# The bias row of a graph network as one fp32r matmul of two rows, and the weights of all layers loaded ahead of layer 0

**Profiler page.** How to read it: one execution, slowest core, us unless ns; L and a number is a source line. 1 busy time by engine, 2 the same in 40 slices (tenths; PEclk the granted TensorE clock), 3 DMA queues, 4 the chain that set the end, 5 groups by cost and what they waited for, 6 DMA issues and landing times.

```text
span 3793.8 us, 73413 instructions
## 1 busy us (share of the span) xinstructions
PE 3006.4 (79%) x9918; PEld 1716.5 (45%) x9919; DVE 2239.3 (59%) x5684; ACT 2397.9 (63%) x3266; POOL 2552.6 (67%) x2561
## 2 busy tenths in 40 slices
PE   1218898888888878887878888867888888888888
PEld 1214454545445444444444444434545455455454
DVE  7745565656555456666555555645556555655655
ACT  5626676666666556666666666645666666666665
POOL 7937777777777577766666666627766666666662
PEclk9999999999999989999999999988999999999999
DMA  3077777777777678776767677747776666766663
GB/s 121 0 257 229 233 237 234 232 237 233 237 233 235 190 225 240 236 213 208 219 212 226 211 219 213 215 135 221 228 207 198 200 201 201 210 194 204 204 201 110
DMA packets 357027, 783.25 MB, mean 206 GB/s; under 512 B 137423, under 2 KB 137552, under 8 KB 356260
## 3 DMA queue, kind: packets, MB, share of 16 engines
q0 software_dynamic: 199680, 654.47, 58.0%
q10 hardware_dynamic: 55808, 102.78, 7.7%
q1 hardware_dynamic: 100772, 19.61, 2.8%
HBM read 725.25 MB, written 51.38 MB: 205 GB/s over the span
## 4 chain that ended last, share of the span: by engine, by line
issue 27%; POOL 16%; DVE 13%; PE 11%; ACT 11%; ACTq 10%; DVEq 9%; DMA 3%; POOLq 0%
POOL rows L378 13%; ACT hi_ps L533 7%; DVE part_lo L781 6%; DVEq L785 4%; POOL rows L263 4%; ACTq L225 3%; PE agg_ps L923 3%; PE agg_ps L920 2%; DVE onehot L775 2%; ACT part_hi L530 2%; PE agg_ps L921 2%; PE prod_ps L868 2%; DMA rows<-table,src_slot 2%; DVE onehot_next L792 1%; PE prod_ps L872 1%
## 5 line engine op out<-in xcount | busy, mean ns | idle before, releaser
L378 POOL DMA_INDIRECT rows<-table,src_slot x2496 | 2370.6, 950 | 1161.8 <-issue 856.8
L533 ACT ACTIVATE hi_ps<-rows 128x512 fp32r<-128x512 f32 x1872 | 1070.7, 593 | 1064.9 <-DVE part_lo L781 404.8
L781 DVE TENSOR_TENSOR part_lo<-rows,hi_ps 128x512 fp32r<-128x512 f32 x1872 | 1225.7, 682 | 463.7 <-ACT hi_ps L533 435.8
L920 PE MATMUL agg_ps<-part_hi,onehot 128*128 128x512 f32 x1872 | 918.4, 491 | 552.3 <-DVE part_lo L781 551.8
L530 ACT ACTIVATE part_hi<-rows 128x1536 fp32r<-128x1536 f32 x624 | 916.7, 1469 | 0.0
L775 DVE TENSOR_SCALAR onehot<-window,dst_rel 128x128 fp32r<-128x128 bf16 x1872 | 440.0, 303 | 745.4 <-issue 694.7
L920 PEld LDWEIGHTS agg_ps<-part_hi,onehot 128*128 128x128 f32 x1872 | 380.2, 203 | 907.6 <-issue 844.3
L921 PE MATMUL agg_ps<-part_lo,onehot 128*128 128x512 f32 x1872 | 788.0, 421 | 0.0
L923 PE MATMUL agg_ps<-rows,whole_hot 128*128 128x512 f32 x1248 | 687.7, 634 | 0.0
L921 PEld LDWEIGHTS agg_ps<-part_lo,onehot 128*128 128x128 f32 x1872 | 384.5, 205 | 111.8 <-issue 49.1
L868 PE MATMUL prod_ps<-weight_a,aggT 128*128 128x512 f32 x784 | 362.4, 605 | 1.2 <-ACT aggT L423 1.2
(11 more groups left out here) (109 smaller groups left out, 1976.0 us busy)
## 6 DMA issues: line engine op xcount, KB each, us to landing
rows<-table,src_slot POOLq DMA_INDIRECT x2496, 3.8
mine<-table ACTq DMA_DIRECT2D x147, 256.0 KB, 4.4
table<-z ACTq DMA_DIRECT2D x98, 256.0 KB, 4.6
pair<-x_rows ACTq DMA_DIRECT2D x49, 256.0 KB, 4.9
y_rows<-z ACTq DMA_DIRECT2D x49, 256.0 KB
src_slot<-src_cols SPq DMA_DIRECT2D x632, 2.0 KB, 3.3
rows<-x_rows SPq DMA_DIRECT2D x3, 2048.0 KB, 17.7
table<-rows ACTq DMA_DIRECT2D x3, 2048.0 KB, 17.3
```

The costliest lines, as they stand in the source:

```text
L378: pool.indirect_dma_start(rows[:, s, c * D:(c + 1) * D], None, table[layer], bass.IndirectOffsetOnAxis(ap=src_slot[:, s, c:c + 1], axis=0))\
L533: act.activation(hi_ps[:, (s * PAIRED + c) % HI_BANKS, :], rows[:, s, c * D:(c + 1) * D], ACT.Copy).then_inc(hi_ps_made, 1)
L781: dve.tensor_tensor(part_lo[:, s % SPLIT, c * D:(c + 1) * D], rows[:, s, c * D:(c + 1) * D], hi_ps[:, (s * PAIRED + c) % HI_BANKS, :], ALU ...
L920: pe.matmul(to, hot, part_hi[:, q, c * D:(c + 1) * D], start=False, stop=False)
```

**Starting point.**

| what | value |
|---|---|
| median of 3 runs | 3794.04 us (3790.89 to 3798.29) |
| profiled execution, its own time | 3795.64 us |
| span of its profile | 3793.8 us |
| granted TensorE clock, mean | 0.939 of full speed |
| busy share PE / DVE / ACT / POOL | 79% / 59% / 63% / 67% |
| chain that ended last | issue 27%, POOL 16%, DVE 13%, PE 11%, ACT 11%, ACTq 10%, DVEq 9%, DMA 3% |
| stages by the gathers' issues | before layer 0: to 251.5 us; layer 0 to 1326; layer 1 to 2551; layer 2 to the end |

**Task.**

```python
def _gcn_layer(x, W, b, src, dst, n_nodes):
    h = x @ W
    deg = segment_sum(ones, dst) + 2.0
    dinv = rsqrt(deg)
    norm = dinv[src] * dinv[dst]
    agg = segment_sum(h[src] * norm[:, None], dst)
    agg = agg + h * (2.0 * dinv * dinv)[:, None]
    return agg + b

h = relu(_gcn_layer(x, W1, b1, ...))
h = relu(_gcn_layer(h, W2, b2, ...))
x = _layernorm(x + h)
out_l = segment_sum((x @ W_l.T + b_l)[src], dst) / maximum(deg, 1.0)[:, None]
x = _layernorm(x + out_l + x @ W_r.T)
```

**Change tried.** The bias rows of layers 0 and 1 are kept as `bias_pair`, a tile of 33 partitions in fp32r: partition 0 has the value rounded to fp32r, partition 32 what the rounding left, and the others zero. `ones` becomes 33 rows of fp32r. VectorE makes both before it scales the input, from four rows that SyncE loads into `pair`. The bias of layer 2 is loaded in the same place. The weights of layer 2 get places of their own in `stage`, whose content has been stored by then, and are loaded behind the other two, before layer 0. On ScalarE the line that makes `part_hi` is written behind the second `hi_ps` copy and not ahead of the third, which leaves the order of copies and waits as it was.

```diff
+        weight_l = stage[:, 0:KD, :]
+        weight_r = stage[:, KD:2 * KD, :]
-        ones = sb("ones", [1, P], fp32)
+        ones = sb("ones", [LOW_ROW + 1, P], fp32r)
+        bias_pair = sb("bias_pair", [LOW_ROW + 1, 2, D], fp32r)
...
-            sp.dma_start(bias[0:1, :], b1).then_inc(bias_loaded[0], 16)
+            sp.dma_start(bias[:, :], bl.to_broadcast([P, D])).then_inc(bias_loaded, 16)
+            for row in (0, LOW_ROW):
+                sp.dma_start(pair[row:row + 1, 0, :], b1).then_inc(bias_rows_loaded, 16)
+                sp.dma_start(pair[row:row + 1, 1, :], b2).then_inc(bias_rows_loaded, 16)
...
             sp.dma_start(weight_b[:, :, :], w2.rearrange("(k p) n -> p k n", p=P)).then_inc(weights_loaded[1], 16)
+            sp.dma_start(weight_l, wl.rearrange("(k p) n -> p k n", p=P)).then_inc(weights_loaded[2], 16)
+            sp.dma_start(weight_r, wr.rearrange("(k p) n -> p k n", p=P)).then_inc(weights_loaded[2], 16)
...
             for layer in range(3):
-                if layer == 1:
-
-                    sp.wait_ge(prod_done[0], TILES)
-                    sp.dma_start(bias[0:1, :], b2).then_inc(bias_loaded[1], 16)
-                    sp.dma_start(weight_a[:, :, :], wl.rearrange("(k p) n -> p k n", p=P))\
-                      .then_inc(weights_loaded[2], 16)
-                if layer == 2:
-
-                    sp.wait_ge(prod_done[1], TILES)
-                    sp.dma_start(bias[:, :], bl.to_broadcast([P, D])).then_inc(bias_loaded[2], 16)
-                    sp.dma_start(weight_b[:, :, :], wr.rearrange("(k p) n -> p k n", p=P))\
-                      .then_inc(weights_loaded[2], 16)
...
                             for c in range(PAIRED):
-                                if c == HI_BANKS:
-                                    act.activation(part_hi[:, s % SPLIT, :], rows[:, s, 0:PAIRED * D],
-                                                   ACT.Copy).then_inc(hi_made, 1)
                                 act.wait_ge(lo_made, pieces_done + (s * PAIRED + c + 1))
                                 act.activation(hi_ps[:, (s * PAIRED + c) % HI_BANKS, :], rows[:, s, c * D:(c + 1) * D],
                                                ACT.Copy).then_inc(hi_ps_made, 1)
+                                if c == HI_BANKS - 1:
+                                    act.activation(part_hi[:, s % SPLIT, :], rows[:, s, 0:PAIRED * D],
+                                                   ACT.Copy).then_inc(hi_made, 1)
...
             link(dve.reciprocal(dinv[:, :], degree[:, :]))
+
+            zero_row = window[0:LOW_ROW + 1, 0:P].rearrange("p (o n) -> p o n", o=1).to_broadcast([LOW_ROW + 1, 2 * KD, P])
+            link(dve.tensor_scalar(bias_pair[:, :, :].rearrange("p l (k n) -> p (l k) n", n=P), zero_row, 0.0, None, ALU.is_lt))
+            link(dve.tensor_scalar(ones[:, :], window[0:LOW_ROW + 1, 0:P], 0.0, None, ALU.is_ge))
+            dve.wait_ge(bias_rows_loaded, 64)
+            dve.tensor_copy(bias_pair[0:1, :, :], pair[0:1, :, :]).then_inc(bias_pair_made, 1)
+            low = slice(LOW_ROW, LOW_ROW + 1)
+            link(dve.tensor_copy(bias_pair[low, :, :], pair[low, :, :]))
+            dve.tensor_tensor(bias_pair[low, :, :], pair[low, :, :], bias_pair[low, :, :], ALU.subtract)\
+               .then_inc(bias_pair_made, 1)
...
-                weight = [weight_a, weight_b, weight_a][layer]
+                weight = [weight_a, weight_b, weight_l][layer]
...
-                        pe.matmul(to, ones[:, :], bias[0:1, :], start=True, stop=False)
+                        pe.matmul(to, ones[:, :], bias_pair[:, layer, :], start=True, stop=False)
```

More of the change, by code:

```diff
@@ L20 @@
 PAIRED = 3
+LOW_ROW = 32
 HI_BANKS = 2
@@ L174, in gnn_program @@
         own_weights_made = sem("own_weights_made")
-        bias_loaded = [sem(f"bias_loaded{n}") for n in range(3)]
+        bias_rows_loaded = sem("bias_rows_loaded")
+        bias_loaded = sem("bias_loaded")
+        bias_pair_made = sem("bias_pair_made")
         table_stored = [sem(f"table_stored{n}") for n in range(4)]
@@ L347, in _ @@
             pool.memset(unit[:, :], 1.0).then_inc(consts_made, 1)
-            pool.memset(ones[:, :], 1.0).then_inc(consts_made, 1)
             pool.memset(ident[:, :], 0.0).then_inc(consts_made, 1)
             pool.memset(twice[:, :], 0.0).then_inc(consts_made, 1)
-            pool.wait_ge(consts_made, 7)
+            pool.wait_ge(consts_made, 6)
             for m, v in ((ident, 1.0), (twice, SELF_LOOP_W)):
@@ L385, in _ @@
         def _(act):
-            act.wait_ge(consts_made, 9)
+            act.wait_ge(consts_made, 8)
             with act.Fori(0, COLS // (2 * COUNT)) as i:
@@ L506, in _ @@
                 if layer == 1:
+                    act.wait_ge(bias_pair_made, 2)
                     act.dma_start(pair[:, 0, :], x[0:P, :]).then_inc(pair_loaded, 16)
@@ L602, in _ @@
             dve.tensor_copy(dst_rel[:, :], dst_c).then_inc(digits_made, 1)
-            dve.wait_ge(consts_made, 9)
+            dve.wait_ge(consts_made, 8)
             dve.wait_ge(digits_made, 2)
@@ L757, in _ @@
                     for j in range(KD):
-                        block_j = weight_b[:, j, j * P:(j + 1) * P]
+                        block_j = weight_r[:, j, j * P:(j + 1) * P]
                         dve.tensor_tensor(block_j, block_j, ident[:, :], ALU.add).then_inc(own_weights_made, 1)
-                    dve.wait_ge(bias_loaded[2], 16)
+                    dve.wait_ge(bias_loaded, 16)
                 dve.reg_mov(seen, 0)
@@ L825, in _ @@
         def _(pe):
-            pe.wait_ge(consts_made, 9)
+            pe.wait_ge(consts_made, 8)
             wide_zeros = zeros[:, :].rearrange("p (o n) -> p o n", o=1).to_broadcast([P, KD, P])
@@ L871, in multiply @@
                         for j in range(KD):
-                            last = pe.matmul(to, pair[:, 1, j * P:(j + 1) * P], weight_b[:, j, :], start=False,
+                            last = pe.matmul(to, pair[:, 1, j * P:(j + 1) * P], weight_r[:, j, :], start=False,
                                              stop=(j == KD - 1))
@@ L927, in _ @@
                     pe.wait_ge(weights_loaded[layer], 16)
-                    pe.wait_ge(bias_loaded[layer], 16)
+                    pe.wait_ge(bias_pair_made, 2)
                 else:
```

**After the run.** The kernel now needs 1.7% less time.

| | before | after |
|---|---|---|
| median | 3794.01 us (3790.89 to 3798.29) | 3731.94 us (3726.38 to 3732.86) |
| ratio | | 0.9833, 95% interval 0.9816 to 0.985 |
| span of the profile | 3793.8 us | 3729.5 us |

What follows compares the result with a forecast made beforehand. It held that the gathers, not TensorE, set the pace in layer 0, and that ScalarE and VectorE waited partly for TensorE in layer 1. The terms -12 - 2 - 2 + 4 gave -12 us, so 3782 us, range 3763 to 3799 us.

Steps and rivals of the forecast that it cites:

- The sum: Whole kernel: -12 - 2 - 2 + 4 = -12 us, so 3782 us.
- -12 us in layer 1, from ScalarE and VectorE waiting less for TensorE: Layer 1: 38 waits of ScalarE and VectorE for TensorE, at up to 0.8 us, halved as most are short: -12 us.
- -2 us from the bias on the chain at the ends of the layers: Last two tiles of layer 0 and last of layer 1: the bias is on the chain of waits, -2 us.
- -2 us from loads that no longer share the engines with the last stores: Layer ends: later weight loads stop sharing DMA engines with last stores (6.11 us, against a median 4.6 us), -2 us.
- +4 us ahead of layer 0: Before layer 0: VectorE waits for four row loads and does five small operations, 6 us, partly hidden by store traffic: +4 us.
- 0 for the extra loads beside the first gathers: Start of layer 0: two more 1 MB loads beside the first gathers are taken up by the eight slots, 0 us.
- The way to the other side, about 3802 us: Delay ahead of layer 0 passes on in full (+7 us), extra loads cost 3 us, layer 1 gives nothing; slower, chance 0.10.
- faster by over 0.2%: Whole kernel: chance 0.55 of this, against 0.35 for within 0.2% and 0.10 for slower by over 0.2%.

**Why the prediction was wrong.**

The main cause of the gain is none of the work that was changed: 63.5 us came from layer 2, where VectorE's loop lay in another place in its program. The bias code put five instructions ahead of the layer loops in VectorE's program. Before, on each of 25 repeated passes of layer 2, VectorE stood 3.6 us between the branch back and the head of its loop over eight groups, ran that one instruction, and stood 2.9 us more, in which an 8 KB instruction fetch started every time. The reading that fits is that the head was the last instruction of a fetched block. Moved by five instructions VectorE waits only once: 0.26 us instead of 2.9 us behind the head. With five dead memsets as the only difference from the kernel before, the time was 3738.2 us, ratio 0.9856 (0.984 to 0.9873); with the whole change but the bias rows made on GpSimd, and so VectorE's code where it was before, 3790.0 us, ratio 0.9984 (0.9974 to 0.9993); with the whole change, ratio 0.9833.

Point by point:

- **The sum had terms only for layers 0 and 1, their ends and the start, and so put layer 2 at nothing, without a reason.** This is the step that failed. It took for granted that a layer whose instructions are unchanged takes unchanged time. Layer 2 went from 1243.2 to 1179.7 us, more than the whole gain of 62 us. A sign was there to be read: before its one-hot matrices in layer 2 VectorE had 322 us of idle time that ended at "issue", with single waits of up to 9.0 us, and issue led the chain with 27%. The Trainium skill (Runtime: NRT & Kernel Launch, section Instruction fetch mechanics) says that a taken branch whose target is not in the engine's window forces a fetch before execution can go on. The trace agrees: 3.6 us at the branch back in layer 2, before and after, with two or three fetches started in nearly every such gap. The same section gives refill blocks of 16 KiB, that is 256 instructions. Here the runs differ: the fetches are of 8192 bytes, and with 128 dead memsets in place of five the stall was there and the kernel took 3799.2 us, so what repeats here is 8 KB. Whether a block is 8 KB long, or VectorE waits for the half of a longer one, was not separated.
- **"-12 us in layer 1, from ScalarE and VectorE waiting less for TensorE."** Wrong too: layer 1 took 1226.8 us after 1224.4 us. TensorE did get 61 us back (112.1 to 51.2 us for the bias, 0.52 us each, where 0.3 to 0.45 us and 70 to 80 us in all had been forecast), but with the bias in fp32 again and all else as changed, the kernel took 3730.5 us against 3731.9 us. GpSimd's wait for TensorE in layer 1 stayed at 146 us in both. The forecast took 38 waits, up to 0.8 us of each, and half of that, which makes up to 15 us and not 12; half was a guess at how many of them the bias decides, and these runs show none. From the first gather of layer 1 to its last it was 1165.5 us with the short bias matmul and 1166.2 us with the long one, with VectorE's code moved; 1161.0 and 1160.8 us with it not moved. That moved code goes with 4 to 5 us more in layer 1 (1165.1 us with five memsets alone, 1164.9 us with 128) was not followed up. TensorE waited 217 us in layer 1 for the low parts that VectorE makes before the change, and 238 us after it, so an earlier end of the bias went at least in part into a longer wait.
- **"-2 us from the bias on the chain at the ends of the layers."** About right on the chain: at the end of layer 0 the two places fell by 0.63 and 0.62 us. In the time of the whole kernel no run shows it.
- **"-2 us from loads that no longer share the engines with the last stores."** Right in kind, too small: the last store of layer 0 landed in 2.03 us instead of 6.11 us, that of layer 1 in 2.36 us instead of 5.82 us. The stretch from the last gather of layer 0 to the first of layer 1 fell from 30.7 to 25.8 us. In the run with the bias back in fp32 it was 26.6 us, so some 4 of these 5 us are the loads. The last store of layer 0 took 2.03 us in the three kernels with the loads moved, and 5.92 to 6.11 us in the three without. The gain at the end of layer 1 did not last to the first gather of layer 2, which began only 0.9 us earlier than before.
- **"+4 us ahead of layer 0."** Right: the first gather began at 254.7 instead of 251.5 us.
- **"0 for the extra loads beside the first gathers."** Right: the gathers of layer 0 took 1042.6 us from first to last, after 1044.0 us.
- **The way to the other side, about 3802 us** (the full delay ahead of layer 0, costly loads, nothing in layer 1), did not come, though its last part did: layer 1 gave nothing.
- **The direction, "faster by over 0.2%" with a chance of 0.55,** came true by luck. With VectorE's code where it was before, the work of the change measured 6 us, or 0.16%, which is half of the 12 us forecast and lies within 0.2%.

Why 2.6 us of VectorE a pass (2.89 less 0.26) cost 2.5 us of the kernel (63.5 us over 25 passes): in layer 2 the gathers do not set the pace. VectorE and ScalarE hand pieces to each other, TensorE waits for the low parts, and GpSimd waits for TensorE to free a slot. Take 66 us out of VectorE, and TensorE's wait for the low parts falls from 185.0 to 142.3 us and GpSimd's from 158.8 to 99.0 us. The mean granted clock of layer 2 rose from 0.93 to 0.96 with it, in the run with only five memsets too. It was 0.92 in the two kernels where the stall was back. With five memsets as the only difference TensorE has the same work, so the clock follows from the shift; how much of the gain it carries was not separated.

One thing stays open, and it speaks against the reading by blocks as it stands. By the author's count of the built program, which no trace here can confirm, the head of VectorE's layer-1 loop lies exactly 6 x 128 instructions ahead of that of layer 2, and yet it shows no second gap in any of the traces (median 262 or 263 ns). That the place of the code makes the stall is shown; the rule by which a place is good or bad is not.

**What to carry to other kernels.**

A change that adds or drops a few instructions on an engine moves every loop behind them. Where an engine's loops run over many fetched blocks, and "issue" ends long idle times right behind the branch back, a shift by a few dead instructions is a cheap thing to try, and should be tried before a gain or a loss is put down to the change itself. Freeing a busy engine (79% here) pays only where the chain of waits passes through it: 61 us of TensorE came out of this kernel, and putting them back changed its time by nothing that could be measured (3730.5 against 3731.9 us). The weights that a later layer needs were better loaded ahead of layer 0 than beside the last stores of the layer before it, where the last store of layer 0 took 6.11 us and not 2.03 us.

**What the runs showed of the hardware.**

- A long loop pays at each branch back: between the branch and the loop head VectorE stood 3.6 us in layer 2 and 4.2 to 4.3 us in layer 1 (median of 25 passes each), before and after. In layer 0, whose loop is shorter, as it lacks the statistics code, it was 0.3 us. That is some 90 and 110 us of VectorE that are still there in layers 2 and 1.
- Behind the head of the layer-2 loop VectorE stood another 2.9 to 3.3 us a pass where its code lay in a bad place: 2887 ns before the change, 3267 ns with the bias rows made on GpSimd, 3117 ns with 128 dead memsets. It was 263 ns after the change, with five dead memsets, and with the bias matmul back in fp32.
- The page of the profile shows it only as a small queue. The instruction queue after the change, and before it (packets, MB, share of 16 engines):

```profile
q14 instruction: 729, 5.97, 0.5%
```

```profile
q14 instruction: 754, 6.18, 0.5%
```

Twenty-five packets and 0.2 MB, in a row whose share reads 0.5% either way, mark over 60 us.
